# The front of a cross-attention kernel: x in two halves behind the third weight chunk, small constants, queries in other banks, gathers in two pairs

### What does this kernel compute?

```python
# layer 0: cross attention, 16 heads of 32, on layernorm(x), keys and values from ctx_1024
q = _split_heads(Q @ W_q.T + b_q)
k = _split_heads(K @ W_k.T + b_k)
v = _split_heads(V @ W_v.T + b_v)
scores = jnp.einsum('bhqd,bhkd->bhqk', q, k) * scale
scores = jnp.where(mask == 0, -jnp.inf, scores)
attn = jax.nn.softmax(scores, axis=-1)
out = jnp.einsum('bhqk,bhkd->bhqd', attn, v)
out @ W_o.T + b_o
...
x = x + _L0_xattn_ref(_layernorm(x, axis=-1), ctx_1024, ctx_1024, mask_Bx1x1xS2_ik0, ...)
x = x + _L0_ffn_ref(_layernorm(x, axis=-1), weight, aux_weight1, aux_weight2, bias)
# _L0_ffn_ref: tanh(((h @ weight) @ aux_weight1) @ aux_weight2 + bias)
```

### Which lines change?

- x is loaded in two halves, each with a semaphore of its own, behind the third chunk of the two feed-forward weights instead of in one piece behind the second.
- The constants have 16 rows instead of 128; the column of row offsets is folded into the table that the routing matmul multiplies, and the row numbers are a plain copy from PSUM.
- The value weight is issued behind `rows_ready`, and the third weight and the output bias behind the mask rows.
- VectorE takes the statistics of the first half of x, then the row numbers and the mask rows, then the statistics of the second half.
- GpSimd issues two gathers, then the last low part of the second weight, then the two other gathers, then the low parts of the query weight.
- The query product writes banks 4 to 7 and the transposed context banks 0 to 3 (before: the other way round). The high parts of query tiles 0 and 1 come ahead of their low parts, and the wait for the low query part moves from the value product to the key product.
- ScalarE takes the high parts of the query weight behind the first `raw_p12`, and the others in another order.

```diff
@@ -42,17 +42,16 @@
 Q_PARTS, K_PARTS = (0, 1, 0), (0, 0, 1)
 
 
-C_P, C_BEFORE, C_SLOT, C_FIRST, C_ONES, C_TILE, NCONST = 0, 1, 17, 33, 161, 289, 290
+C_BEFORE, C_SLOT, C_FIRST, C_ONES, C_TILE, NCONST = 0, 16, 32, 160, 288, 289
 
 
 def constants():
 
-    c = np.zeros((P, NCONST), np.float32)
-    c[:, C_P] = np.arange(P)
+    c = np.zeros((NT, NCONST), np.float32)
     t = np.arange(NT)
     c[:NT, C_BEFORE:C_BEFORE + NT] = t[:, None] < t[None, :]
     c[:NT, C_SLOT:C_SLOT + NT] = t[None, :]
-    c[:NT, C_FIRST:C_FIRST + P] = t[:, None] * P
+    c[:NT, C_FIRST:C_FIRST + P] = t[:, None] * P + np.arange(P)[None, :]
     c[:NT, C_ONES:C_ONES + P] = 1.0
     c[:NT, C_TILE] = t
     return c
@@ -124,7 +123,7 @@
         kst_hi, kst_lo = split("kst", [P, HG, GK], r_xT)
         x1, x_late = at("x1", [P, QT, D], F32, r_xT), at("x_late", [P, QT, D], F32, r_xT + 8 * KB)
 
-        const = at("const", [P, NCONST], F32, r_cT)
+        const = at("const", [NT, NCONST], F32, r_cT)
         mask_sb, masked, mbias = (at(n, [NT, P], dt, r_cT + (i + 4) * KB) for i, (n, dt) in enumerate(
             (("mask_sb", I32), ("masked", F32), ("mbias", F32))))
         ctxT_hi, ctxT_lo = split("ctxT", [P, KC, GK], r_cT)
...
@@ -312,8 +312,10 @@
                              .rearrange("p a (b c) -> p (a b) c", c=P), mT_lo[:, :].bitcast(F32)).then_inc(m_rows, 16)
 
             for kc in range(KC):
-                if kc == 2:
-                    sp.dma_start(x_sb[:, :, :], x.rearrange("(t p) d -> p t d", p=P)).then_inc(x_in, 16)
+                if kc == KC - 1:
+                    for half in range(2):
+                        sp.dma_start(x_sb[:, 2 * half:2 * half + 2, :],
+                                     x[half * 2 * P:(half + 1) * 2 * P, :].rearrange("(t p) d -> p t d", p=P)).then_inc(x_in[half], 16)
                 sp.dma_start(w1_raw[:, kc, :], w1[:, kc, :]).then_inc(w12_in[kc], 16)
                 sp.dma_start(w2_raw[:, kc, :], w2[:, kc, :]).then_inc(w12_in[kc], 16)
                 if kc == 0:
@@ -323,16 +325,15 @@
             sp.dma_start(wq_raw[:, :, :], wq).then_inc(wq_in, 16)
             sp.dma_start(bqkv_c[:, :], bqkv).then_inc(bqkv_in, 16)
             sp.dma_start(wk_raw[:, :, :], wk).then_inc(wk_in, 16)
+            sp.wait_ge(rows_ready, 2)
             sp.dma_start(wv_raw[:, :, :], wv).then_inc(wv_in, 16)
-            sp.dma_start(bo_b[:, :], bo.partition_broadcast(P)).then_inc(bo_in, 16)
-            sp.dma_start(w3_raw[:, :, :], w3).then_inc(w3_in, 16)
-
             sp.wait_ge(ones_set, 3)
             sp.wait_ge(p12_ps, KC)
             sp.dma_start(ks[MAX_ROW:MAX_ROW + 2, :, :].bitcast(F32).rearrange("p h (a n) -> p (h a) n", n=P),
                          less_rows[:, :].unsqueeze(1).to_broadcast([2, H * GT, P])).then_inc(ks_rows, 16)
-            sp.wait_ge(rows_ready, 2)
             mask_in_rows(0)
+            sp.dma_start(w3_raw[:, :, :], w3).then_inc(w3_in, 16)
+            sp.dma_start(bo_b[:, :], bo.partition_broadcast(P)).then_inc(bo_in, 16)
             for m in range(2):
                 stack_q(m)
             sp.wait_ge(ctxT_ps, GT)
@@ -515,27 +516,49 @@
 
 
             pe.wait_ge(xT_h, QT)
-            for m in range(HG):
-                cols = slice(m * P, (m + 1) * P)
-                pe.wait_ge(p12_raw, m + 1)
-                for left, right in ((wq_hi, xT_hi), (wq_hi, xT_lo), (wq_lo, xT_hi)):
+            pe.wait_ge(wq_h, 1)
+
+            def query_high(m):
+                pe.wait_ge(xT_l, m + 1)
+                for right in (xT_hi, xT_lo):
                     if right is xT_lo and m == 0:
                         pe.wait_ge(xT_l, QT)
                     for kc in range(KC):
-                        if left is wq_lo and m == 0:
-                            pe.wait_ge(wq_l, kc + 1)
-                        ins = M.matmul(ps[:, m, :], left[:, kc, cols], right[:, kc, :], start=left is wq_hi and right is xT_hi and kc == 0,
-                                       stop=left is wq_lo and kc == KC - 1)
+                        if m == 0:
+                            pe.wait_ge(wq_h, kc + 1)
+                        M.matmul(ps[:, 4 + m, :], wq_hi[:, kc, m * P:(m + 1) * P], right[:, kc, :],
+                                 start=right is xT_hi and kc == 0, stop=False)
+
+            def query_low(m):
+                for kc in range(KC):
+                    if m == 0:
+                        pe.wait_ge(wq_l, kc + 1)
+                    ins = M.matmul(ps[:, 4 + m, :], wq_lo[:, kc, m * P:(m + 1) * P], xT_hi[:, kc, :], start=False, stop=kc == KC - 1)
                 ins.then_inc(q_ps, 1)
-                if m >= 1:
-                    for j in ((0, 1), (2, 3), ())[m - 1]:
-                        pe.wait_ge(ctx_in[j], 16)
-                        transposes(4 + j, lambda c: ctx_sb[:, j, c * P:(c + 1) * P]).then_inc(ctxT_ps, 1)
+
+            def transpose_ctx(j):
+                pe.wait_ge(p12_raw, j + 1)
+                pe.wait_ge(ctx_in[j], 16)
+                transposes(j, lambda c: ctx_sb[:, j, c * P:(c + 1) * P]).then_inc(ctxT_ps, 1)
+
+            query_high(0)
+            query_high(1)
+            query_low(0)
+            query_low(1)
+            transpose_ctx(0)
+            transpose_ctx(1)
+            query_high(2)
+            query_low(2)
+            transpose_ctx(2)
+            transpose_ctx(3)
+            query_high(3)
+            query_low(3)
 
             pe.wait_ge(wk_l, KC)
             pe.wait_ge(ctxT_l, GT)
             for m in range(HG):
                 cols = slice(m * P, (m + 1) * P)
+                pe.wait_ge(q_l, m + 1)
                 product(4 + m, lambda kc: (wk_hi[:, kc, cols], wk_lo[:, kc, cols]),
                         lambda kc: (ctxT_hi[:, kc, :], ctxT_lo[:, kc, :])).then_inc(k_ps, 1)
             def one_pass(n):
@@ -545,8 +568,6 @@
                 if n < V_PASSES:
                     if n == 0:
                         pe.wait_ge(wv_l, KC)
-                    if n % BANK_PASSES == 0:
-                        pe.wait_ge(q_l, bank + 1)
                     left, right = ((ctxT_hi, wv_hi), (ctxT_hi, wv_lo), (ctxT_lo, wv_hi))[which]
                 else:
                     if n == V_PASSES:
...
@@ -726,34 +744,41 @@
                     act.wait_ge(p12_mean, 1)
                 A.activation(w12_hi[:, m, :], w12_raw[:, m, :], ACT.Identity, bias=minus_mean[:, m:m + 1]).then_inc(p12_h, 1)
 
-            raw_p12(0)
-            raw_p12(1)
-            for t in range(QT):
+
+            def high_xT(t):
                 act.wait_ge(xT_ps, t + 1)
                 high(xT_hi[:, :, t * P:(t + 1) * P], ps[:, 4 + t, :].rearrange("p (a c) -> p a c", c=P), xT_h)
-            raw_p12(2)
-            raw_p12(3)
+
+            def high_wv(kc):
+                act.wait_ge(wv_in, 16)
+                high(wv_hi[:, kc, :], wv_raw[:, kc, :], wv_h)
+
+            raw_p12(0)
+            act.wait_ge(wq_in, 16)
+            for kc in range(KC):
+                high(wq_hi[:, kc, :], wq_raw[:, kc, :], wq_h)
+            for t in range(QT):
+                high_xT(t)
+            for m in range(1, KC):
+                raw_p12(m)
             act.wait_ge(wk_in, 16)
             for kc in range(KC):
                 high(wk_hi[:, kc, :], wk_raw[:, kc, :], wk_h)
             act.wait_ge(bqkv_in, 16)
             high_q(0)
-            act.wait_ge(wv_in, 16)
-            for kc in range(2):
-                high(wv_hi[:, kc, :], wv_raw[:, kc, :], wv_h)
             high_q(1)
             high_ctx(0)
             high_ctx(1)
-            for kc in range(2, KC):
-                high(wv_hi[:, kc, :], wv_raw[:, kc, :], wv_h)
+            high_wv(0)
+            high_wv(1)
             high_q(2)
             high_ctx(2)
             high_ctx(3)
+            high_wv(2)
+            high_wv(3)
+            high_q(3)
             act.wait_ge(w3_in, 16)
-            for kc in range(2):
-                high(w3_hi[:, kc, :], w3_raw[:, kc, :], w3_h)
-            high_q(3)
-            for kc in range(2, KC):
+            for kc in range(KC):
                 high(w3_hi[:, kc, :], w3_raw[:, kc, :], w3_h)
             for m in range(HG):
                 high_k(0, m)
...
@@ -860,14 +883,17 @@
             G.memset(ones32[:, :], 1.0).then_inc(ones_set, 1)
             G.memset(ones[:, :].bitcast(F32), 1.0).then_inc(ones_set, 1)
             G.memset(less_rows[:, :], -1.0).then_inc(ones_set, 1)
-            for kc in range(1, KC):
+            def low_w2(kc):
                 pool.wait_ge(w2_h, kc)
                 G.tensor_tensor(w2_lo[:, kc, :], w2_raw[:, kc, :], w2_hi[:, kc, :].bitcast(F32), ALU.subtract).then_inc(w2_l, 1)
-            for kc in range(KC):
-                if kc == GATHER_AT:
-                    pool.wait_ge(rows_ready, 1)
-                    gather(0, ctx_sb)
-                low_chunk(wq_lo, wq_raw, wq_hi, wq_h, wq_l, kc)
+
+            low_w2(1)
+            low_w2(2)
+            pool.wait_ge(rows_ready, 1)
+            gather(0, ctx_sb, range(2))
```

(49 more changed lines are left out.)

### Where does the old version spend its time?

The page is one execution under the profiler, slowest core; times in us unless marked ns, Lnnn a source line. Parts: engine busy times, 40 slices in busy tenths (PEclk is TensorE's granted clock), DMA queues, the critical chain, the costliest instruction groups (busy, mean ns, idle before and its releaser), DMA issues.

```text
span 165.7 us, 2059 instructions; the slowest of 8 cores (163.4 to 165.7 us)
## 1 busy us (share of the span) xinstructions
PE 148.6 (90%) x736; PEld 98.2 (59%) x736; DVE 109.7 (66%) x214; ACT 79.1 (48%) x121; POOL 79.7 (48%) x52
## 2 busy tenths in 40 slices
PE   0669886993999999999999999999999989999991
PEld 0537665682888888878864434345433326888890
DVE  0517996143254567777797856758699896699862
ACT  3121478862655322122258968448478962211341
POOL 1002679998660000004993997969849640000081
PEclk9995999999999999999999999999999999999999
DMA  4979998999909996535025000000000002000015
GB/s 129 141 168 365 316 338 210 198 297 163 211 27 232 227 262 210 211 67 191 0 32 229 0 0 0 4 4 0 0 4 2 2 4 67 8 2 0 0 63 190
DMA packets 8976, 18.95 MB, mean 114 GB/s; under 512 B 1394, under 2 KB 2306, under 8 KB 8322
## 3 DMA queue, kind: packets, MB, share of 16 engines
q1 hardware_dynamic: 8642, 17.73, 40.4%
q0 software_dynamic: 320, 1.05, 2.1%
HBM read 11.24 MB, written 1.05 MB: 74 GB/s over the span
## 4 chain that ended last, share of the span: by engine, by line
PE 63%; DMA 15%; POOL 5%; SPq 5%; issue 5%; DVE 3%; ACT 2%; POOLq 0%
PE ps L559 13%; PE ps L410 10%; DMA ctx_sb<-in_ctx,rows_i 10%; PE ps L393 7%; PE ps L395 7%; PE ps L394 7%; PE ps L439 7%; PE ps L429 5%; DMA w_raw<-in_w 5%; PE ps L447 4%; DVE m_run L973 3%; POOL sums L858 3%; SPq L318 3%; POOL ctx_sb L834 2%; SPq L317 2%
## 5 line engine op out<-in xcount | busy, mean ns | idle before, releaser
L973 DVE TENSOR_REDUCE m_run<-ps 128x1 f32<-128x512 f32 x64 | 44.0, 692 | 16.9 <-PE ps L410 16.3
L698 ACT ACTIVATE prob<-ps 128x1024 f32<-128x1024 f32 x32 | 31.3, 1023 | 12.4 <-PE ps L429 12.0
L858 POOL TENSOR_TENSOR sums<-prob 128x2048 f32<-128x2048 f32 x7 | 32.1, 4589 | 10.4 <-ACT prob L698 10.4
L410 PE MATMUL ps<-ks,qs 97*128 97x512 f32 x64 | 26.7, 420 | 0.4 <-DVE m_run L973 0.4
L429 PE MATMUL ps<-qs,ks 99*128 99x512 f32 x64 | 20.3, 411 | 0.0
L410 PEld LDWEIGHTS ps<-ks,qs 97*128 97x128 f32 x64 | 11.9, 187 | 13.7 <-DVE m_run L973 10.1
L841 POOL TENSOR_TENSOR wf_lo<-wf_raw,wf_hi 128x512 fp32r<-128x512 f32 x4 | 5.1, 1291 | 28.4 <-ACT wf_hi L670 28.4
L439 PE MATMUL ps<-prob,vals 128*32 128x512 f32 x128 | 17.0, 604 | 0.0
L899 POOL TENSOR_TENSOR y_out<-y_out,x 128x512 f32<-128x512 f32 x3 | 3.9, 1295 | 23.9 <-ACT y_out L817 23.9
L429 PEld LDWEIGHTS ps<-qs,ks 99*128 99x128 f32 x64 | 11.3, 189 | 6.6 <-ACT prob L698 3.2
L471 PE MATMUL ps<-w_hi 128*128 128x512 f32 x16 | 6.1, 520 | 7.5 <-ACT w_hi L670 7.5
(11 more groups left out here) (135 smaller groups left out, 325.6 us busy)
## 6 DMA issues: line engine op xcount, KB each, us to landing
w_raw<-in_w SPq DMA_DIRECT2D x8, 256.0 KB, 8.0
x_sb<-in_x SPq DMA_DIRECT2D x1, 1024.0 KB, 11.2
wq_raw<-in_wq SPq DMA_DIRECT2D x1, 1024.0 KB, 10.3
wk_raw<-in_wk SPq DMA_DIRECT2D x1, 1024.0 KB
wv_raw<-in_wv SPq DMA_DIRECT2D x1, 1024.0 KB
w_raw<-in_w SPq DMA_DIRECT2D x1, 1024.0 KB, 27.5
qs<-qst_hi SPq DMA_DIRECT2D x4, 256.0 KB, 8.0
ks<-kst_hi SPq DMA_DIRECT2D x4, 256.0 KB, 3.8
```

The costliest lines, as they stand in the source:

```text
L410: M.matmul(ps[:, 4 + turn % 2, :], qs[0:MASK_ROW + 1, h, qt * P:(qt + 1) * P], ks[0:MASK_ROW + 1, h, :], start=True, stop=True).then_inc(n ...
L698: A.activation(prob[:, u % 4, 2 * half:2 * half + 2, :], ps[:, 2 * half:2 * half + 2, :], ACT.Exp, scale=SCALE).then_inc(exp_done, 1)
L858: G.tensor_tensor(sums[:, pair % 2, :, :], prob[:, u % 4, :, :], prob[:, u % 4 + 1, :, :], ALU.add).then_inc(sum_done, 1)
L973: V.tensor_reduce(dst, ps[:, 4 + turn % 2, :], AX, ALU.max).then_inc(nat_done, 1)
```

### How long did it take before?

| what | value |
|---|---|
| time, median of 3 runs (lowest to highest) | 166.78 us (166.33 to 168.35) |
| the profiled execution: its time, its span on the slowest core | 167.57 us, 165.7 us |
| TensorE (PE) busy | 150.6 us, 91% of the span |
| VectorE (DVE), ScalarE (ACT), GpSimd (POOL) busy | 109.8, 79.3, 79.9 us |
| chain of waits, share of the span | PE 63%, DMA 14%, POOL 6%, SyncE's queue 5%, issue 5% |
| transfers: busy share of the DMA engines in 10 to 25 us | 0.93 to 1.05 |

### Faster or slower?

New time over old: 1.041, so slower.

| | before | changed |
|---|---|---|
| median of the timed runs (lowest to highest) | 167.56 us (166.33 to 170.02) | 174.64 us (173.7 to 189.75) |
| ratio | | 1.041, 95% interval 1.031 to 1.051 |
| the profiled execution: time, span of the slowest core | 167.57, 165.7 us | 173.7, 171.9 us |
| span, median of the eight cores | 164.8 us | 169.6 us |
| TensorE, VectorE busy on the slowest core | 150.6, 109.8 us | 150.9, 116.7 us |

The execution of 189.75 us was a disturbed one and is not in the ratio. The kernel became 4.1% slower, where a gain of 1.8 us had been forecast. TensorE's work is the same; VectorE is "busy" 6.9 us longer with the same 214 instructions, and the key product starts 6.16 us later, as much as the span grew (6.2 us).

A forecast was written before the change was run, and what follows sets the result against it. TensorE was taken as nearly full: 3.35 us of waits removed less 1.9 us of later start gave about 1.5 us, with some tenths from clock and queue 1.8 us, so 166.8 - 1.8 = 165.0 us, range 163.4 to 166.8.

The forecast's parts named there:

- a gain of 1.8 us: At the key product: about 1.5 us net plus some tenths from clock and shorter queue, reaching the end as 165.0 us.
- the moved work: VectorE's second row statistics, aggregates and last chunk's low part, 2.26 us, now after the row numbers, ahead of normalised x.
- a 0.4 us gain: Before the row numbers: small constants let the second weight chunk land perhaps 0.4 us sooner, estimated from 127 KB less.
- about 1.9 us later: Start of x's transposes and first query: VectorE's later work delays them about 1.9 us, which TensorE can't fill.
- The gather waits: TensorE's waits before the key product for gathered context tiles, 0.94 and 1.68 us, both expected to go.
- The wait for the low query part: TensorE's 0.73 us wait before the key product for the query weight's last low part, expected to go.
- the 3.35 us forecast: TensorE waits removed before the key product: 0.73 + 0.94 + 1.68 = 3.35 us.
- strongest way to slower: At the first maxima: third weight and output bias delay the query stacks, TensorE waits, 168 us; no chance of its own.

### Why was the prediction wrong?

**Main cause.** x is normalised by VectorE in four pieces, 0.54 us each. The change made the kernel 4.1% slower (174.64 us) because it moved 2.3 us of VectorE's work (row statistics and a low part) behind the row numbers; the normalisation of x then started just when GpSimd began the four back-to-back subtractions for the query weight's low parts, and VectorE was held until they ended: one piece took 5.35 us on the slowest core, and 5.31 us or more on seven of eight. With only a wait added that keeps those subtractions behind the normalised x, the changed kernel took 167.11 us (ratio to before 0.992). With VectorE's order put back it took 167.46 us (ratio 1.000). The kernel before with nothing but that order changed took 175.42 us (ratio 1.044), with the hold on three of its eight cores and a loss partly from late weight chunks on two others.

**The step that failed.** The forecast priced the moved work at its own length: 2.26 us less a 0.4 us gain, "so the transposes of x and the first query start about 1.9 us later". The first query started 37.63 - 27.34 = 10.29 us later on core 0 (7.4 us on the median core, 35.2 against 27.9), in three parts:
- 3.18 us until the normalisation starts (22.98 to 26.16). 2.4 us are the moved work and row numbers 0.23 us later; 0.8 us more is the first 128x4 operation held behind GpSimd's single subtraction (1.63 us against 0.83 before). On the median core the normalisation starts 1.7 us later, so the length of the moved work was priced about right; the sum had no term for what it would then meet.
- 4.8 us for the held piece (5.35 against 0.54 us).
- about 2.3 us because TensorE stood idle for 6.34 us and then ran at its lower clock: the granted clock was 1.00 in 19 to 25 us, 0.57 in 26 to 31 us, when it stood idle, and 0.50 in 31.5 to 36.9 us, which is 1.2 GHz of 2.4 (the rows stand below). With 24 additional matmuls put into TensorE's wait only to keep it busy, the way from the first transposes to the first query took 3.64 instead of 6.07 us and the kernel 171.0 us; the hold itself stayed on five cores.

The busy times by stretch of the changed kernel, core 0 (busy us of TensorE, its weight loads, VectorE, ScalarE and GpSimd, then the granted clock, DMA share and GB/s):
```profile
19.00:25.00 6.00, 4.65 (x21) 3.25 (x20) 4.96 (x16) 0.25 (x2) 4.26 (x4) 1.00 0.87 258
26.00:31.00 5.00, 0.00 (x0) 0.00 (x0) 4.96 (x2) 1.55 (x3) 4.98 (x5) 0.57 0.70 216
31.50:36.90 5.40, 5.34 (x20) 4.49 (x20) 2.90 (x7) 1.79 (x3) 0.00 (x0) 0.50 0.00 0
```

The trace of before held the clue. Rows of VectorE and of GpSimd in the kernel before, core 0:
```profile
19.92 0.83 DVE L931 TENSOR_SCALAR nw<-mv 128x4 f32<-128x4 f32 x1
20.79 0.17 DVE L932 TENSOR_SCALAR nw<-nw 128x4 int32<-128x4 int32 x1
...
25.01 1.29 DVE L945 TENSOR_TENSOR xT_lo<-ps,xT_hi 128x512 fp32r<-128x512 f32 x2
```
```profile
17.26 1.30 POOL L865 TENSOR_TENSOR w_lo<-w_raw,w_hi 128x512 fp32r<-128x512 f32 x1 [3.39 <-ACT w_hi L670]
19.17 1.56 POOL L865 TENSOR_TENSOR w_lo<-w_raw,w_hi 128x512 fp32r<-128x512 f32 x1 [0.61 <-ACT w_hi L670]
...
25.87 5.01 POOL L841 TENSOR_TENSOR wq_lo<-wq_raw,wq_hi 128x512 fp32r<-128x512 f32 x4
```
The first 128x4 operation of the chain took 0.83 us at 19.92, the ones behind it 0.16 or 0.17 us, and its end at 20.75 is the end of GpSimd's subtraction (19.17 + 1.56 = 20.73). VectorE's subtractions from PSUM, in contrast, took their usual 0.65 us beside the query weight's subtractions. Nor was every operation on SBUF held: two row statistics took 1.28 us at 17.31, beside GpSimd's subtraction of 17.26 to 18.56, as much as elsewhere. The Trainium skill, "SBUF — State Buffer", section "Who interferes with whom", says that GpSimd shares a port pair with VectorE, that a VectorE instruction in a 2-port mode or with two SBUF inputs contends for it, and that the loser fully blocks rather than slows down. These rows agree as far as they go: the subtraction with one operand in PSUM and the statistics with one input in SBUF were not held. They don't show which mode the held TENSOR_SCALAR ran in.

**What was right.** The gather waits went: a gather landed 7.4 us (median) after its issue instead of 13.6, and TensorE waited for none. The wait for the low query part went too. From the first query to the key product core 0 took 12.86 instead of 16.99 us, 4.1 us less, against the 3.35 us forecast. On the median core it took 12.85 instead of 15.2 us, because several cores had waited less for their gathers (cores 5 and 6 not at all). With the hold removed by the added wait, the key product came 0.7 us sooner than before on the median core, and the ratio of the times was 0.992 (0.988 to 0.996); the quickest executions of the two overlap, so that a part of the 1.8 us forecast is really there is likely but not shown.

**What was small or didn't come.** The row numbers came at 19.80 instead of 19.57 us on core 0, but at 18.2 instead of 19.9 us on the median core, now that the statistics no longer stand ahead of them. What the smaller constants did for this was not tried alone; the table made from them (`place`) was no earlier, at 14.6 against 13.9 us on the median core. The first product started at 5.3 to 8.1 us over the cores in the changed kernel and at 5.3 to 7.9 us before; the slowest core of the changed profile (0) was the latest starter, which may explain part of its distance to the others. The third weight and the bias behind the mask rows cost nothing: TensorE didn't wait for a stack in the front. The prediction's strongest way to slower, that these two transfers ahead of the query stacks make the first maxima late, was the wrong one.

**What stays open.** Whether the changed kernel with VectorE's old order is faster than the kernel before (0.988 to 1.012), and whether the late weight chunks on two cores without a hold, in the kernel before with only the order changed, came of that order.

### What carries over to other kernels?

Before moving VectorE work, look at what GpSimd does where the instructions behind it will land: a run of back-to-back GpSimd tensor operations can hold a single VectorE instruction for the whole run, so the price is the length of the run and not that of the moved work. Look for it in the trace before the change, as one instruction of a row of equals that is several times longer and ends where a GpSimd instruction ends. If a critical VectorE result and a GpSimd run become ready together, let GpSimd wait for the result: one added wait took the changed kernel from 174.64 to 167.11 us here.

### What did the runs show of the hardware that was not expected?

- A held VectorE instruction did not get in between GpSimd's: a piece that started 0.09 to 0.15 us ahead of GpSimd's recorded start took 5.31 to 5.35 us and ended about 0.3 us behind the last of the four subtractions (4.91 to 4.93 us together), on seven cores. The Trainium skill, "SBUF — State Buffer", section "Who interferes with whom", has the lock held for the whole instruction; here one VectorE instruction was held for four of GpSimd's in a row, and the measurement decides. On core 4, where the first piece started 0.54 us ahead, the two took turns, 1.49 us a piece, and the span was 166.5 us. How far ahead VectorE has to be is open: in the kernel before with only the order changed, pieces that started 0.57 us ahead were held for 5.8 us on two cores.
- A small instruction was held as long as a large one: one of 128x4 elements took 5.46 us, in the kernel before with only VectorE's order changed.
- Gathers being issued by GpSimd did not hold VectorE: before, the four pieces took 0.53 to 0.70 us beside them on the eight cores.
- The idle stretch cost TensorE twice, once as a wait and once as half speed behind it: 6.34 us of waiting were followed by about 2.3 us of loss. Shorter waits did it too, but not each time: with GpSimd made to wait for the normalised x, core 3 waited 1.31 and 1.54 us and its next eight transposes took 1.94 us, while core 0 waited 1.34 and 1.54 us and its transposes took 1.11. The Trainium skill, "TensorE: Matmul & The Clock Gate", section "What's actually happening", tells of the two levels, 1.2 and 2.4 GHz, set by how busy the array has lately been; the granted clock of 0.50 and the transposes at 1.97 us, against 1.11 with additional matmuls in the wait, agree.
